# Softmax denominators of an attention kernel: from TensorE to folds of 32 by 32 squares on VectorE and partial sums in DRAM

**Profile.** One profiled execution on the slowest core, in us unless ns is written; L12 is line 12 of the kernel. 1 busy time (PEld: TensorE's weight loads), 2 busy tenths in 40 slices (PEclk: granted clock), 3 DMA queues, 4 the chain that ended last, 5 costly groups with the idle time before them and its releaser, 6 DMA issues.

```text
span 472.6 us, 7354 instructions; the slowest of 8 cores (467.2 to 472.7 us)
## 1 busy us (share of the span) xinstructions
PE 448.9 (95%) x2432; PEld 150.5 (32%) x2432; DVE 365.9 (77%) x503; ACT 338.3 (72%) x453; POOL 325.8 (69%) x253
## 2 busy tenths in 40 slices
PE   7897989999999999999999999999999999999991
PEld 3534342323323233233332332322322233222230
DVE  5747959998798897998979878776777677786683
ACT  4567667677687776777777778777877778777762
POOL 4865999889968969799697242674656657556761
PEclk9989989999999999999999999999999999999997
DMA  8200000011020020200202011010100101010010
GB/s 224 87 1 2 1 0 1 0 38 35 10 60 2 12 59 2 48 23 11 60 1 49 22 31 39 12 24 18 32 19 12 39 3 29 22 26 25 1 41 24
DMA packets 22973, 13.50 MB, mean 29 GB/s; under 512 B 18170, under 2 KB 22676, under 8 KB 22804
## 3 DMA queue, kind: packets, MB, share of 16 engines
q1 hardware_dynamic: 22932, 12.99, 10.2%
HBM read 6.69 MB, written 3.30 MB: 21 GB/s over the span
## 4 chain that ended last, share of the span: by engine, by line
PE 84%; ACT 5%; DVE 4%; issue 3%; POOL 2%; DMA 1%; SPq 0%; ACTq 0%; DVEq 0%; POOLq 0%
PE turn_ps L591 54%; PE s_ps L564 16%; ACT p L728 3%; PE turn_ps L586 3%; PE turn_ps L604 2%; PE turn_ps L494 2%; PE acc_ps L475 2%; POOL y L1133 2%; PE turn_ps L475 1%; POOL tap_out L1128 1%; PE turn_ps L531 1%; PE s_ps L558 1%; DVE y L883 1%; PE acc_ps L494 1%; PE turn_ps L342 1%
## 5 line engine op out<-in xcount | busy, mean ns | idle before, releaser
L728 ACT ACTIVATE p<-s_ps 128x896 f32<-128x896 f32 x336 | 292.2, 916 | 90.3 <-PE s_ps L564 89.3
L591 PE MATMUL turn_ps<-p,h 128*64 128x448 f32 x1344 | 293.7, 554 | 0.0
L1010 DVE TENSOR_TENSOR acc_ps<-acc_ps,p 128x896 f32<-128x896 f32 x202 | 221.9, 1098 | 42.0 <-ACT p L728 31.7
L1148 POOL TENSOR_TENSOR acc_pool<-acc_pool,p 128x896 f32<-128x896 f32 x57 | 119.3, 2093 | 49.2 <-ACT p L728 48.3
L591 PEld LDWEIGHTS turn_ps<-p,h 128*64 128x64 f32 x1344 | 80.2, 136 | 129.6 <-issue 127.6
L564 PE MATMUL s_ps<-fg 51*128 51x448 bf16 x672 | 99.2, 355 | 4.5 <-ACT p L728 3.7
L1133 POOL TENSOR_TENSOR y<-y,tap_out 128x448 f32<-128x448 f32 x70 | 87.7, 1253 | 13.5 <-ACT tap_out L750 7.2
L564 PEld LDWEIGHTS s_ps<-fg 51*128 51x128 bf16 x672 | 24.5, 93 | 117.9 <-ACT p L728 82.3
L1148 POOL TENSOR_TENSOR acc_pool<-p 128x896 f32<-128x896 f32 x13 | 27.3, 2100 | 36.5 <-ACT p L728 35.1
L1128 POOL TENSOR_SCALAR tap_out<-x,taps 128x448 f32<-128x448 f32 x60 | 48.0, 800 | 0.0
L1155 POOL TENSOR_TENSOR scaled<-o,rden 128x448 f32<-128x448 f32 x13 | 14.8, 1138 | 24.0 <-DMA rden<-rden_hop 24.0
(11 more groups left out here) (98 smaller groups left out, 243.5 us busy)
## 6 DMA issues: line engine op xcount, KB each, us to landing
rden<-rden_hop SPq DMA_DIRECT2D x26, 112.0 KB, 2.8
out<-out_block SPq DMA_DIRECT2D x13, 224.0 KB, 2.1
x<-in_x SPq DMA_DIRECT2D x1, 1682.0 KB, 10.1
x<-in_x SPq DMA_DIRECT2D x6, 232.0 KB, 6.4
fg<-stack SPq DMA_TRANSPOSE x52, 2.4
den_hop<-den SPq DMA_DIRECT2D x26, 1.8 KB
x<-in_x SPq DMA_DIRECT2D x1, 290.0 KB, 3.4
out<-out_block SPq DMA_DIRECT2D x2, 112.0 KB, 1.7
```

The source lines that it names most:

```text
L591: mm = pe.matmul(mem.o_of(a)[ch, 0:BP], mem.h[:, q, m, ch], mem.p[:, (a * FULL + m) % SLOTS, i, :], start=(m == 0), stop=False)
L728: act.activation(mem.p[:, n % SLOTS, :, :], mem.s_ps[:, u % 2, :, 0:BP], ACT.Exp)\
L1010: dve.tensor_tensor(to, before, tile, ALU.add).then_inc(s["dve_sums"], 1)
L1148: pool.tensor_tensor(mem.acc_pool[:, :, :], before, tile, ALU.add).then_inc(s["pool_sums"], 1)
```

**Timings so far.**

| what | before |
|---|---|
| three timed runs, median | 474.42 us (474.14 to 474.82) |
| the profiled execution's own time | 474.72 us |
| its span (slowest core of 8) | 472.7 us (cores 467.2 to 472.7) |
| TensorE matmuls busy | 448.9 us, 95% |
| VectorE busy | 365.9 us, 77% |
| ScalarE busy | 338.3 us, 72% |
| GpSimd busy | 325.8 us, 69% |

**Reference program.**

```python
# x (32, 56, 56, 64): depthwise 3 x 3 convolution, then attention over the 3136 positions of each image
def conv(x, kernel):                     # kernel (3, 3, 64), its middle tap set to 0
    out = conv_general_dilated(x, k_hwio, (1, 1), 'SAME', feature_group_count=64)
    return out + x

def attention(x, kernel_f, kernel_g, kernel_h, gamma):
    xf = x.reshape(B, N, C)              # N = 3136, C = 64
    f = einsum('bnc,cd->bnd', xf, kernel_f)      # d = 8
    g = einsum('bnc,cd->bnd', xf, kernel_g)
    h = einsum('bnc,cd->bnd', xf, kernel_h)      # d = 64
    s = einsum('bnd,bmd->bnm', g, f)
    beta = softmax(s, axis=-1)
    o = einsum('bnm,bmc->bnc', beta, h).reshape(B, H, W, C)
    return gamma * o + x
```

**Change tried.** TensorE makes the denominators of the last block only. In the other blocks VectorE folds the left tile of exponentials (`fold_left`) and the joined total (`fold_total`): each 32 by 32 square is turned and its rows are summed, so that a 128 x 448 part becomes 128 x 14, four partial sums (one for each 32 partitions) of each query. The left tile is no longer added to the totals. The partial sums go to DRAM in two transfers, and come back in three, spread over the partitions, six terms for each query; a small reduction in `invert` adds the six. The copy of denominators out of PSUM is gone, the steps of sampling, shifting and inverting stand at earlier units, and the order of the transfers on the queue is another.

```diff
@@ -48,6 +48,8 @@
 UNITS = FULL + 1
 NT = -(-BP // KT)
 SPREAD = 2 * BP // 128
+SQUARE = 32
+PARTS = 3 * BP // SQUARE
 
 PADC = COLS + 2
 PADN = (ROWS + 2) * PADC
...
@@ -90,10 +92,8 @@
 
 
     if a <= BLOCKS:
-        return {"features": 2, "keep_values": 5, "split": 5, "denominators": 9,
-                "keep_denominators": 11, "sample": 12, "shift": 13, "invert": 17,
-                "keep_features": 20}
-    return {"denominators": 4, "keep_denominators": 7, "sample": 8, "shift": 10, "invert": 14}
+        return {"features": 2, "keep_values": 5, "split": 5, "sample": 9, "shift": 10, "invert": 11}
+    return {"sample": 4, "shift": 6, "invert": 9}
 
 
 def feature_tiles(c):
...
@@ -218,11 +218,13 @@
         self.acc_pool = sb("acc_pool", [128, 2, BP])
         self.total = sb("total", [128, 2, BP])
         self.o = sb("o", [128, 2, BP])
-        self.den = sb("den", [128, BP])
+        self.den_part = sb("den_part", [128, PARTS])
+        self.den_terms = sb("den_terms", [128, 6, SPREAD])
         self.den_spread = sb("den_spread", [128, SPREAD])
         self.rden_spread = sb("rden_spread", [128, SPREAD])
         self.rden = sb("rden", [128, BP])
-        self.den_hop = nc.dram_tensor("den_hop", (2, BP), F32, kind="Internal").ap()
+        self.den_hop = nc.dram_tensor("den_hop", (4, 2 * BP), F32, kind="Internal").ap()
+        self.left_hop = nc.dram_tensor("left_hop", (4, BP), F32, kind="Internal").ap()
         self.rden_hop = nc.dram_tensor("rden_hop", (2, BP), F32, kind="Internal").ap()
...
@@ -414,12 +417,20 @@
             def spread_denominators(a):
 
 
-                sp.wait_ge(s["den_kept"], a + 1)
+                sp.wait_ge(s["dve_sums"], SUMS.dve[a, FULL])
+                sp.dma_start(mem.left_hop.rearrange("g (e b) -> (g e) b", e=SQUARE), mem.den_part[:, 2 * BP // SQUARE:PARTS])\
+                    .then_inc(s["den_out"], 16)
+                sp.wait_ge(s["den_folded"], a + 1)
+                sp.dma_start(mem.den_hop.rearrange("g (e b) -> (g e) b", e=SQUARE), mem.den_part[:, 0:2 * BP // SQUARE])\
+                    .then_inc(s["den_out"], 16)
+                sp.wait_ge(s["den_out"], 32 * (a + 1))
+                after(sp, s["den_summed"], a)
+                sp.dma_start(mem.den_terms[:, 0:4, :], mem.den_hop.rearrange("g (p j) -> p g j", j=SPREAD))\
+                    .then_inc(s["den_in"], 16)
                 for i in range(2):
-                    sp.dma_start(mem.den_hop[i:i + 1, :], mem.den[CH * i:CH * i + 1, :]).then_inc(s["den_out"], 16)
-                sp.wait_ge(s["den_out"], 32 * (a + 1))
-                sp.dma_start(mem.den_spread[:, :], mem.den_hop.rearrange("i (p j) -> (i p) j", j=SPREAD))\
-                    .then_inc(s["den_in"], 16)
+                    sp.dma_start(mem.den_terms[64 * i:64 * i + 64, 4:6, :],
+                                 mem.left_hop[2 * i:2 * i + 2, :].rearrange("g (p j) -> p g j", j=SPREAD))\
+                        .then_inc(s["den_in"], 16)
 
             def return_inverses(a):
                 sp.wait_ge(s["inverted"], a + 1)
@@ -434,14 +445,13 @@
             for a in range(ALL):
                 if a < LAST:
 
-
                     B = prepared_in(a + 1)
+                    spread_denominators(a)
                     if B == LAST:
                         turn_features(B)
-                    spread_denominators(a)
+                    return_inverses(a)
                     if query_in(a + 1) is not None:
                         turn_queries(query_in(a + 1))
-                    return_inverses(a)
                     if B is not None and B < LAST:
                         turn_features(B)
                 sp.wait_ge(s["out_made"], a + 1)
@@ -574,7 +584,6 @@
                 if m == 0 and a:
 
                     after(pe, s["o_copied"], a - 1)
-                    after(pe, s["den_kept"], a - 1)
                     if first:
                         pe.wait_ge(s["queries_kept"], TURNED_FIRST)
                         pe.wait_ge(s["features_kept"], BLOCKS)
...
@@ -592,17 +601,17 @@
                                    start=(m == 0), stop=False)
                 mm.then_inc(s["pv_done"], 1)
 
-            def denominators(a):
-
-                if a == LAST:
-
-                    if first:
-                        pe.wait_ge(s["blocks_set"], 3)
-                    pe.matmul(mem.den_of(a)[:, 0:BP], mem.block_ones[:, :], mem.p_left[:, :], start=True, stop=False)
-                pe.wait_ge(s["dve_sums"], SUMS.total[a])
+            def last_denominators():
+
+
+                if first:
+                    pe.wait_ge(s["blocks_set"], 3)
+                pe.wait_ge(s["o_copied"], LAST)
+                pe.matmul(mem.den_ps()[:, 0:BP], mem.block_ones[:, :], mem.p_left[:, :], start=True, stop=False)
+                pe.wait_ge(s["dve_sums"], SUMS.total[LAST])
                 for i in range(2):
-                    mm = pe.matmul(mem.den_of(a)[CH * i:CH * i + CH, 0:BP], mem.ones[:, :], mem.total[:, i, :],
-                                   start=(a < LAST), stop=True)
+                    mm = pe.matmul(mem.den_ps()[CH * i:CH * i + CH, 0:BP], mem.ones[:, :], mem.total[:, i, :],
+                                   start=False, stop=True)
                 mm.then_inc(s["den_done"], 1)
 
             def unit(u):
@@ -638,13 +647,10 @@
                 elif step_at(a, "features", m):
                     pe.wait_ge(s["o_copied"], a)
                     features(B, bank)
-                elif step_at(a, "denominators", m):
+                elif Q is not None and step_at(a, "sample", m):
                     if B is not None:
                         pe.wait_ge(s["stacked"], 2 * (B + 1))
                     pe.wait_ge(s["o_copied"], a)
-                    denominators(a - 1)
-                elif Q is not None and step_at(a, "sample", m):
-                    pe.wait_ge(s["den_kept"], a)
                     sample(Q, bank)
 
             done = 0
...
@@ -938,14 +944,24 @@
                 turned = mem.prep_of(max(B - 1, 0)).bitcast(BF16)
                 dve.tensor_copy(mem.fg[:, 1, block_cols(B)], turned[:, 0:BP]).then_inc(s["queries_kept"], 1)
 
-            def add_left(a, total):
+            def squares(a):
+
+
+
+                return a.rearrange("p (e b) -> p b e", e=SQUARE)
+
+            def fold_left(a):
 
                 dve.wait_ge(s["exp_done"], a * UNITS + FULL + 1)
-                dve.wait_ge(s["dve_sums"], SUMS.dve[a, FULL - 1])
-                for i in range(2):
-                    rows = slice(LEFT * i, LEFT * i + LEFT)
-                    dve.tensor_tensor(total[rows, i, 0:BP], total[rows, i, 0:BP], mem.p_left[rows, :], ALU.add)\
-                        .then_inc(s["dve_sums"], 1)
+                after(dve, s["den_out"], 32 * a)
+                dve.tensor_reduce(mem.den_part[:, 2 * BP // SQUARE:PARTS], squares(mem.p_left[:, :]), AX_X, ALU.add,
+                                  apply_transpose=True).then_inc(s["dve_sums"], 1)
+
+            def fold_total(a):
+
+                dve.wait_ge(s["dve_sums"], SUMS.joined[a])
+                dve.tensor_reduce(mem.den_part[:, 0:2 * BP // SQUARE], squares(mem.total.rearrange("p i n -> p (i n)")),
+                                  AX_X, ALU.add, apply_transpose=True).then_inc(s["den_folded"], 1)
 
             def add_up_first(m):
 
@@ -953,9 +969,10 @@
                 acc = [mem.acc_even[:, :, :], mem.acc_odd[:, :, :]]
                 late = mem.acc_ps[:, :, 0:BP]
                 if m == FULL:
-                    add_left(0, mem.acc_ps)
+                    fold_left(0)
                     dve.wait_ge(s["dve_sums"], SUMS.joined[0] - 1)
                     dve.tensor_tensor(mem.total[:, :, :], late, acc[0], ALU.add).then_inc(s["dve_sums"], 1)
+                    fold_total(0)
                     return
                 if m in (0, 2):
                     return
...
@@ -992,9 +1009,9 @@
                 acc = mem.acc_ps[:, :, 0:BP]
                 if m == FULL:
                     if a < LAST:
-                        add_left(a, mem.acc_ps)
-                        dve.wait_ge(s["den_done"], a)
+                        fold_left(a)
                         add_pool_sum(a, mem.total[:, :, :])
+                        fold_total(a)
                     return
                 if m not in mine or m == mine[0]:
                     return
@@ -1005,30 +1022,27 @@
                     before = mem.p[:, (a * FULL + mine[0]) % SLOTS, :, :]
                 dve.wait_ge(s["dve_sums"], SUMS.dve[a, m] - 1)
                 if a == LAST and m == FULL - 1:
-                    dve.wait_ge(s["den_done"], a)
                     to = mem.total[:, :, :]
                 dve.tensor_tensor(to, before, tile, ALU.add).then_inc(s["dve_sums"], 1)
                 if a == LAST and m == join_at(a):
                     add_pool_sum(a, acc)
 
-            def keep_denominators(a):
-
-                dve.wait_ge(s["den_done"], a + 1)
-                after(dve, s["den_out"], 32 * a)
```

(32 more changed lines are left out.)

**Predicted.** TensorE was taken to bound the kernel where the change acts. 474.4 us less 12.1 us for the removed matmuls gave 462.3, plus half a microsecond for gaps at block edges 462.8 us, range 460.5 to 467.0.

**Outcome.** The edit saved 1.4% of the run time.

The changed kernel is faster, by a little over half of what was forecast. Its undisturbed runs took 467.12 to 470.04 us; a fifth run, disturbed on one die, is left out of the ratio. The ratio to the kernel before is 0.9859 (95% interval 0.9839 to 0.9880). On 474.42 us that is 6.7 us saved (5.7 to 7.6). The forecast was 462.8 us, 11.6 us saved, with a range from 460.5 to 467.0 us. The profiled execution took 467.12 us, its slowest core 465.2 us (472.7 before).

What follows compares the result with a forecast made beforehand.

Steps and rivals of the forecast that it cites:

- The main cause of the gain: TensorE bounds the kernel where the change acts; work that leaves it shortens the path almost one for one.
- the price of a matmul: TensorE, thirteen of fourteen blocks: removing four ones' matmuls saves 0.93 us a block, 12.1 us in all.
- half microsecond for gaps at block edges: TensorE at block edges: half a microsecond added to 462.3 us for gaps, giving 462.8 us.
- VectorE's added work: VectorE, each block: folds of about 0.6 and 1.1 us and a 0.2 us reduction replace 1.9 us, load unchanged.
- such slack: VectorE beside TensorE: over 4 us of slack a block in the first seven blocks, 9 in the later.
- The transfers: Partial sums through DRAM before the inversion: two hops take under 7 us with issue, so VectorE should not wait.
- The rival outcome: VectorE, first seven blocks: turning reductions take say 8 us a block, VectorE bounds, about 478 us; chance of slower 0.05.

**Why the prediction had the right sign and too large a size.**

**The main cause of the gain, as forecast.** TensorE bounds the kernel, and the change takes four float32 matmuls of 448 columns away in each of 13 blocks. With just these put back into the changed kernel, its late blocks took 28.46 us again, the length before the change, instead of 27.71, and blocks 1 to 13 together took 9.2 us longer (382.2 against 373.1 us on core 2). So nothing else in the change gives time back there.

**The failed step: the price of a matmul was read from its busy time.** The forecast took 13.0 us busy for the 56 matmuls, 0.93 us for a block's four, and 13 x 0.93 = 12.1 us. But matmuls are pipelined, and what the page lists for a group overlaps the group before it: in a late block the ones begin at 411.36 us, when the group before is listed until 411.52. What TensorE loses to a group is the distance by which it moves the starts that follow. That was 0.75 us: by the block lengths (28.46 to 27.71), by the starts in the timeline before the change (412.21 less the 411.46 that it would have been), and by the matmuls put back (0.74 to 0.76 a block). The term is 13 x 0.75 = 9.75 us, 2.4 us less than the sum had. By the page "TensorE: Matmul & The Clock Gate" of the Trainium skill, section "Wait — 56ns, not 53.3ns?", matmuls back to back start N / 2.4 GHz and about 2.5 ns apart, an estimate of 189 ns for 448 columns. The float32 matmuls of this trace do not follow each other so: they start in pairs, 7 ns apart within a pair, and one pair begins 0.37 to 0.38 us after the other, about twice that. So only the total agrees: 0.75 us for four, and the estimate gives 0.76.

The forecast's half microsecond for gaps at block edges has no counterpart: each of the blocks 8 to 13 gave the full 0.75 us.

**Second miss: VectorE's added work.** The forecast had the two folds and the small sum at 1.9 us a block, as much as what they replace, on the condition that the turning of squares runs at the usual rate. They take 0.94 + 1.83 + 0.21 = 3.0 us. It is not the turning: in a run that added one more reduction of the same 896 elements a block, in several forms, it took 1.08 us turned and contiguous, 1.03 plain and contiguous, and 1.80 plain over the fold's own view, whose neighbours in a sum lie 28 elements apart. The Trainium skill's page "SBUF — State Buffer", section "Door 1: The DMA port swizzle (why `[64,N]` ≈ `[32,N]`)", says that accesses pay when each goes to a new line of 16 bytes; with a step of 112 bytes every one does, and the measured 1.80 against 1.03 us agrees.

**Third miss: slack is not counted by the stretch.** VectorE has over 3 us to spare in 33 even now, and the forecast argued from such slack (it took what is idle in 33 us for the slack of a block, but the blocks are 30 and 28.5 us long). But the 1.1 us by which the folds make it late meet a fixed handover at unit 9. VectorE splits the features of the second pair out of a bank of PSUM, and TensorE may not write that bank until the last step of the split. Before the change the ones' matmuls waited there, and VectorE was done 0.47 us ahead of them in block 1, 0.88 us in blocks 2, 4 and 6, and 2.15 us or more in 3, 5 and 7. Now the sample, a small matmul that the change moved from unit 12 to unit 9, waits there, and VectorE is 1.1 us later. In blocks 1, 2 and 4 TensorE stops, and those save 0.12, 0.36 and 0.38 us instead of 0.75. With the sample put back at unit 12, blocks 1 to 13 took 371.8 us instead of 373.0 to 373.2; without the fold of the total and with the sample left at 9, 371.8 to 371.9. So 1.2 to 1.4 us went to the two together, and neither does it alone.

**The sum as measured.** 9.75 less 1.2 to 1.4 is about 8.4 us (381.5 to 373.1 us). The time from the start of VectorE's last instruction to the end of the span is longer by 0.4 to 0.8 us from core to core (5.4 to 5.9 us before, 6.2 to 6.5 after), which leaves about 7.7; the profiled spans differ by 7.5 (472.7 and 465.2). The longer end lies in the last record of each core, a branch on TensorE's queue that took 3.3 to 3.8 us before and 4.2 to 4.5 after. The forecast had no term for it. The timed runs give 5.7 to 7.6. The last few tenths lie in the part until block 0 ends, which takes between 72.8 and 79.8 us from core to core and run to run in all these kernels; that part was not taken further, and the cause of the longer branch stays open.

**What held.** The transfers were no path: VectorE stood for none of them. No clock was lost in blocks 1 to 13 of the changed kernel (granted 1.00 over the stretch). The rival outcome, turning reductions several times slower than a usual pass so that VectorE becomes the bound, did not come about, but another limit was near. With one more reduction of about 1.1 us on VectorE in each block, blocks 1 to 13 took 7.5 to 10.6 us longer, nearly all of the 8.4 us or more than that. VectorE was not the bound there either: the late blocks kept their length. In the early blocks that grew, the delay let GpSimd's first addition of the block begin before VectorE's, VectorE's took up to 2.45 us instead of 1.1 to 1.4, TensorE waited 2.2 to 2.5 us for the end of the split, and after some of these waits its clock was granted at half. That the two additions hold each other up is read from the traces; no run kept them apart. In the changed kernel itself they begin within 0.05 us of each other in block 1 on three cores, and there VectorE's still went first.

**What to carry to other kernels.**

Price a removed matmul by how far it moves the starts behind it, and not by its busy row: 0.75 us against 0.93 here. When work moves to an engine with slack, look for the handovers behind it and measure the margin of each: a mean of 3 us free in 33 did not keep TensorE from waiting on a delay of 1.1 us where the margin had been 0.47 or 0.88, and moving the step that waits three units later cost nothing. Look also for instructions of VectorE and GpSimd that begin nearly together: which of them comes first can change with a delay of 1 us, and cost more than the delay. A reduction over a view is priced by its innermost step, so a layout that keeps the 32 summed elements adjacent would have saved 0.75 us of VectorE a block.

**What the runs showed of the hardware that was not expected.**

- A reduction that turns 32 by 32 squares costs nearly as much as a plain one: 1.08 and 1.03 us for 128 x 896 float32. A step of 28 elements in the innermost dimension makes either 1.8 us.
- A stop of 2.50 us in TensorE was followed by a granted clock of 0.50 (1.2 GHz), on core 0 with the matmuls put back from 94 to 97 us, and on core 4 with one more reduction from 90 us on (0.52, then 0.63 in windows of 2 us). There it made eight matmuls take 2.77 us instead of 1.72, so block 1 grew by 3.7 us, for a wait of 2.5. Waits of 2.22 us in the same kernel were followed by 0.50 on core 0 and by 1.00 on core 4.
- VectorE and GpSimd hold each other up. The scaling of the 128 x 8 largest values behind the sample took 0.19 us where GpSimd was idle (272.00 us) and 1.72 where GpSimd was adding; these rows of the changed kernel's timelines, of GpSimd and of VectorE, end together, at 324.25 and 324.29 us:

```profile
322.16 2.09 POOL L1160 TENSOR_TENSOR acc_pool<-acc_pool,p 128x896 f32<-128x896 f32 x1 [2.08 <-ACT p L734]
```

```profile
322.57 1.72 DVE L939 TENSOR_SCALAR stack<-smax 128x8 bf16<-128x8 f32 x1
```

  In the changed kernel it ended 0.04 to 0.05 us after an instruction of GpSimd in all but one of its 14 times (core 0). Its median was 254 ns before and is 1058 after, with the steps at other units. "SBUF — State Buffer" of the Trainium skill, section "SBUF: two separate sides", calls the shared pair of ports an exclusive lock, held for a whole instruction by whichever starts first; the end times here agree. The later blocks show that it cost this kernel's TensorE nothing.
